# Moving the output's multiply by its reciprocal sums from VectorE to GpSimd, and four opening copies to ScalarE

## The edit

In the opening the four copies into `wrows` go from VectorE to ScalarE, behind its first copy of x; each row projection waits for its own copy, not for all four; and GpSimd's clearing of `kx` waits until VectorE has made its small marks (`rows_marked` 8). The values "1", "2" and "3" of group 0 go behind the opening's last maxima, into group 1, in the place of zero multiplies: the first call there runs pieces "3" and "2" and two zero multiplies, the second runs "1" and two zero multiplies.

In the steady part VectorE keeps the reciprocals and drops the multiply for the first 14 half sequences. ScalarE copies bank "O" to a new tile `turned_copy`, after its sixth exponential (n = 0) or its fifth (n = 2), once the reciprocals are made. GpSimd multiplies from that copy, ahead of its fourth clearing in groups with n = 0 or 2. Bank "O" is given back by the reciprocals and the copy. The last two half sequences stay on VectorE.

```diff
@@ bank_free
+            if kind == "O" and at[0] < 2 * B - 2:
+                return [(rs_made, at[0] + 1), (turned_copied, at[0] + 1)]
@@ project_rows
-                pe.wait_ge(wrows_made, 4)
+                pe.wait_ge(wrows_made, 2 * e + n + 1)
@@ later_values
-                    add_zeros(2 * len(pieces))
+                    values(V, *[piece for piece in pieces if piece[0] != "0"])
+                    add_zeros(2)
@@ tensor, opening
-            maxima(2, 7, 8)
-            values(0, "1", "2")
-            maxima(2, 9)
-            values(0, "3")
+            maxima(2, 7, 8, 9)
@@ scalar
+            def copy_turned(hf):
+                if hf >= 0:
+                    act.wait_ge(o_turned, hf + 1)
+                    if hf > 0:
+                        act.wait_ge(attn_made, hf)
+                    act.wait_ge(rs_made, hf + 1)
+                    act.activation(turned_copy[:], bank_of("O", hf), copy).then_inc(turned_copied, 1)
...
             copy_xt(0, bank_of("X", 0))
+            act.wait_ge(w_in, 16)
+            act.wait_ge(wrows_zeroed, 1)
+            for e in range(2):
+                for n in range(2):
+                    act.activation(wrows[:, n, e, :]...[:, :, 0:TERMS, :],
+                                   wqkv[...]...to_broadcast([P, 2, TERMS, D]), copy).then_inc(wrows_made, 1)
...
(n == 0)
-                    exps(G, 4, 5, 6, 7, 8, 9)
+                    exps(G, 4, 5)
+                    copy_turned(2 * b - 1)
+                    exps(G, 6, 7, 8, 9)
(n == 2)
-                    exps(G, 2, 3, 4, 5, 6, 7, 8, 9)
+                    exps(G, 2, 3, 4)
+                    copy_turned(2 * b)
+                    exps(G, 5, 6, 7, 8, 9)
@@ vector
             def normalise(hf):
                 dve.wait_ge(o_turned, hf + 1)
+                if hf > 0:
+                    dve.wait_ge(attn_made, hf)
                 ...
                 dve.reciprocal(rsum[:], ...).then_inc(rs_made, 1)
+                if hf < 2 * B - 2:
+                    return
...
-            (the four dve.tensor_scalar copies into wrows and their two waits)
@@ gpsimd
             pool.wait_ge(ident_made, 1)
+            pool.wait_ge(rows_marked, 8)
             pool.memset(kx[0][:, 2:2 * NG, :], 1.0).then_inc(rows_set, 1)
...
+            def normalise(hf):
+                ...
+                if half == 0 and b > 0:
+                    pool.wait_ge(res_made, b)
+                pool.wait_ge(rs_made, hf + 1)
+                pool.wait_ge(turned_copied, hf + 1)
+                pool.tensor_tensor(attn[...], turned_copy[...], rsum[...].to_broadcast([P, NB, 2 * HG, D]),
+                                   ALU.mult).then_inc(attn_made, 1)
...
-                clear_diagonal(G, 1, 3, 2)
+                clear_diagonal(G, 1, 3)
+                if n == 0 or n == 2:
+                    normalise(half_of(G) if G > 1 else -1)
+                clear_diagonal(G, 2)
                 split_negmax(G + LAG)
```

More of the change, by code:

```diff
@@ L171, in attention_ffn @@
         attn = sb("attn", [P, NB, C], F32)
+        turned_copy = sb("turned_copy", [P, T], F32)
         scr_q = [nc.dram_tensor(f"scr_q{u}", (H * D, TERMS, T), F32, kind="Internal").ap() for u in range(2)]
@@ L245, in attention_ffn @@
         rs_made = sem("rs_made")
+        turned_copied = sem("turned_copied")
         attn_made = sem("attn_made")
@@ L855, in _ @@
             copy_xt(0, bank_of("X", 0))
+            act.wait_ge(w_in, 16)
+            act.wait_ge(wrows_zeroed, 1)
+            for e in range(2):
+                for n in range(2):
+                    act.activation(wrows[:, n, e, :].rearrange("p (f r d) -> p f r d", f=2, d=D)[:, :, 0:TERMS, :],
+                                   wqkv[:, C * n + 32 * e:C * n + 32 * e + 32].rearrange("p (f s d) -> p f s d", f=2, d=D)
+                                   [:, :, 0:1, :].to_broadcast([P, 2, TERMS, D]), copy).then_inc(wrows_made, 1)
             first_parts()
@@ L962, in normalise @@
                 dve.wait_ge(o_turned, hf + 1)
+                if hf > 0:
+                    dve.wait_ge(attn_made, hf)
                 turned = bank_of("O", hf) if hf < 2 * B - 1 else last_out
                 dve.reciprocal(rsum[:], turned.rearrange("p (r w) -> p r w", w=VW // 2)[:, :, D]).then_inc(rs_made, 1)
-                if half == 0 and b > 0:
+                if hf < 2 * B - 2:
+                    return
+                dve.wait_ge(rs_made, hf + 1)
+                if half == 0:
                     dve.wait_ge(res_made, b)
-                dve.wait_ge(rs_made, hf + 1)
                 dve.tensor_tensor(attn[:, :, 64 * half:64 * half + 64].rearrange("p n (r d) -> p n r d", d=D),
@@ L992, in _ @@
             dve.memset(qx[0][:, 2:2 * NG, :], 0.0).then_inc(rows_set, 1)
[L993 to L1000, removed]
             low_parts()
@@ L1161, in clear_diagonal @@
                                        fill=0.0, base=0, channel_multiplier=-1).then_inc(diag_done, 1)
+            def normalise(hf):
+                half, b = hf % 2, hf // 2
+                if hf < 0:
+                    return
+                if half == 0 and b > 0:
+                    pool.wait_ge(res_made, b)
+                pool.wait_ge(rs_made, hf + 1)
+                pool.wait_ge(turned_copied, hf + 1)
+                pool.tensor_tensor(attn[:, :, 64 * half:64 * half + 64].rearrange("p n (r d) -> p n r d", d=D),
+                                   turned_copy[:].rearrange("p (n r w) -> p n r w", n=NB, w=VW // 2)[:, :, :, 0:D],
+                                   rsum[:].rearrange("p (n r) -> p n r", n=NB).unsqueeze(3)
+                                   .to_broadcast([P, NB, 2 * HG, D]), ALU.mult).then_inc(attn_made, 1)
             def add_attention(b):
```

## The program it belongs to

```python
qkv = x @ w_qkv                                   # 16 heads of 8 channels
att = softmax(causal(q @ k.T / sqrt(8)))          # per head, 512 x 512
x = layernorm(x + att @ v)
gate, up = x @ wg.T, x @ wu.T                     # hidden 384, weights are int32 / 127
x = layernorm(x + (silu(gate) * up) @ wd.T)
```

## The kernel as it stood

| | |
|---|---|
| median of 3 runs | 336.63 us |
| profiled execution | 335.88 us |
| its span | 334.1 us |
| TensorE matmul busy | 311.5 us, 93% |
| VectorE busy | 289.1 us, 87% |
| ScalarE busy | 225.2 us, 67% |
| GpSimd busy | 185.4 us, 55% |
| mean granted TensorE clock | 0.989 |

### Profiler output for the unedited kernel

How to read it: one execution, slowest core, us unless ns; L and a number is a source line. 1 busy time by engine, 2 the same in 40 slices (tenths; PEclk the granted TensorE clock), 3 DMA queues, 4 the chain that set the end, 5 groups by cost and what they waited for, 6 DMA issues and landing times. The chain is left out here.

```text
span 334.1 us, 9402 instructions
## 1 busy us (share of the span) xinstructions
PE 311.5 (93%) x2922; PEld 189.9 (57%) x2928; DVE 289.1 (87%) x1262; ACT 225.2 (67%) x441; POOL 185.4 (55%) x333
## 2 busy tenths in 40 slices
PE   7598989999999999999999999999999998999990
PEld 2243446556555655655564556556555545989980
DVE  7697878999899899989998998999899885867674
ACT  3241549788878978887887889788778984434220
POOL 7932133664483556457445735663534779787533
PEclk9799999999999999999999999999999999999997
DMA  5669314375456426544561644275200000011122
GB/s 157 240 182 335 89 42 130 94 268 155 129 188 184 142 69 256 150 137 159 198 192 36 254 131 130 94 257 151 81 2 6 16 23 2 0 55 42 34 63 63
DMA packets 33585, 41.23 MB, mean 123 GB/s; under 512 B 3072, under 2 KB 17408, under 8 KB 33536
## 3 DMA queue, kind: packets, MB, share of 16 engines
q1 hardware_dynamic: 33376, 40.38, 38.1%
q10 hardware_dynamic: 160, 0.26, 0.3%
HBM read 21.23 MB, written 18.87 MB: 120 GB/s over the span
## 5 line engine op out<-in xcount | busy, mean ns | idle before, releaser
L956 DVE CUSTOM_DVE_ANT_0 masked<-psum,mask 128x384 bf16<-128x384 f32 (+3 forms) x512 | 213.9, 486 | 17.5 <-PE psum L511 17.2
L840 ACT ACTIVATE pt<-psum 128x512 f32<-128x512 f32 x320 | 169.5, 596 | 33.4 <-PE psum L493 30.9
L1160 POOL TENSOR_SCALAR_AFFINE_SELECT pt<-pt 128x512 f32<-128x512 f32 x128 | 79.1, 637 | 90.3 <-ACT pt L840 90.1
L511 PE MATMUL psum<-kx,qx 33*128 33x384 f32 (+3 forms) x512 | 97.3, 345 | 0.6 <-issue 0.3
L534 PE MATMUL psum<-pt,vx 128*32 128x256 f32 (+2 forms) x1280 | 89.2, 386 | 1.2 <-POOL pt L1160 1.2
L493 PE MATMUL psum<-qx,kx 35*128 35x384 f32 (+3 forms) x512 | 90.2, 338 | 0.0
L511 PEld LDWEIGHTS psum<-kx,qx 33*128 33x128 f32 x512 | 59.7, 185 | 39.4 <-issue 14.4
L493 PEld LDWEIGHTS psum<-qx,kx 35*128 35x128 f32 x512 | 60.3, 185 | 16.4 <-issue 6.5
L534 PEld LDWEIGHTS psum<-pt,vx 128*32 128x32 f32 x1280 | 31.0, 108 | 34.4 <-POOL pt L1160 11.6
L956 DVE DVE_READ_ACCUMULATOR2_ANT nm<- 128x1 f32 x512 | 42.5, 83 | 0.0
L917 ACT ACTIVATE sg<-psum 128x512 f32<-128x512 f32 x24 | 14.4, 598 | 26.7 <-PE psum L740 21.7
(11 more groups left out here) (77 smaller groups left out, 292.0 us busy)
## 6 DMA issues: line engine op xcount, KB each, us to landing
scr_q<-parts SPq DMA_DIRECT2D x16, 512.0 KB, 3.8
scr_k<-parts SPq DMA_DIRECT2D x16, 512.0 KB, 5.0
qx<-scr_q SPq DMA_DIRECT2D x62, 128.0 KB, 2.6
kx<-scr_k SPq DMA_DIRECT2D x60, 128.0 KB, 2.7
xa<-L_attn_x SPq DMA_DIRECT2D x8, 256.0 KB, 3.3
res<-L_attn_x SPq DMA_DIRECT2D x8, 256.0 KB, 2.9
out<-yo SPq DMA_DIRECT2D x8, 256.0 KB, 2.3
qx<-nm_T SPq DMA_DIRECT2D x64, 8.0 KB
```

Source lines behind the costliest of these rows:

```text
L511: last = pe.matmul(bank[:, col:col + width], qx[u][at:at + KM, 2 * g + hh // 2, P * i:P * i + P].bitcast(F32R), kx[u][at:at + KM, 2 * g + ...
L840: act.activation(pt[G % 2][:, n, :], bank_of("S", G, n), ACT.Exp, scale=SM_SCALE).then_inc(exp_done, 1)
L956: dve.tensor_tensor_reduce(masked[count % 4][:, 0:width], bank[:, col:col + width], mask[:, T - width:T], -1.0, 3.0e38, ALU.add, ALU.min, ...
L1160: pool.affine_select(out=blocks, in_=blocks, pattern=[[0, HG], [1, P]], compare_op=ALU.is_ge, fill=0.0, base=0, channel_multiplier=-1).the ...
```

## Expected

TensorE was taken to bound the steady part, VectorE following, but not the opening. Opening -7.7, GpSimd's multiply +3.1 and +0.3 sum to -4.3 us from 336.6; predicted 332.2 us, range 327.5 to 336.

## On the chip

The edit saved 1.0% of the run time.

The changed kernel took 332.15 us (median of 11 runs, 330.85 to 334.94); the kernel before took 335.43 us beside it (11 runs, 335.32 to 338.92). The ratio is 0.9897, 95% interval 0.9869 to 0.9925. The forecast was 332.2 us. The profiled execution of the changed kernel took 332.81 us, with a span of 331.1 us and a granted clock of 0.991 on average.

A forecast was written before the change was run, and what follows sets the result against it.

The forecast's parts named there:

- The opening's copies: Opening: four ScalarE copies take 1.0 us, off the path; row projections start at 7.94 instead of 11.94, 4.0 us earlier.
- The forecast's 1.5 us for a clock that does not fall: Opening: at the full clock the four row projections take 3.9 us instead of 5.40, another 1.5 us gained.
- The marks and the held clearing: Opening: VectorE's marks end before 4.72, GpSimd's memsets shift by some 1.1 us; takes back perhaps 0.3 us.
- DMA: the rival: Opening: stores end only 2.5 us earlier; group 1's maxima or first loaded row maxima wait; 335.3 us, chance 0.18.
- The 5.5 us: Opening: the first reduction moves from 18.86 to about 13.4, taken whole as gain; lower end 2.5 us.
- The moved values: Meeting of opening and group 1: two VectorE idle times, 1.20 and 0.96 us, go; gain 2.2 us, ends 0.6 and 2.7.
- the opening's sum: Opening: 5.5 us from the earlier first reduction and 2.2 us from the moved values, together -7.7 us.
- VectorE's relief: Steady part: 5.9 us of work off VectorE bring nothing; the rival, up to 5.3 us gained, 323.6 us, chance 0.05.
- The steady cost: Steady part: GpSimd's multiply costs 3.1 us over six sequences and 0.3 us in the last group; ScalarE's copy costs 0.
- the ScalarE term: Steady part: 14 copies of 0.60 us hide in ScalarE's idle time or slack, cost 0; upper end 2.8 us.
- GpSimd's multiply: Steady part, n = 2: 0.74 us each, delaying the split and TensorE's turn by 0.52 us in six sequences, +3.1 us.
- The rival of a slow multiply: Steady part: GpSimd's multiply takes 2.6 us, adding 21 us, 350 us in all; decides from about 1.5 us; chance 0.06.

The follow-up runs named there:

- e2_copies: Kernel before with only the opening's four copies by ScalarE and the held clearing; group 0's values stay in place; median 335.16 us, ratio 0.9869.
- e9: e1_opening with four zero multiplies instead of two at each of the two calls that now hold values; median 331.67 us, ratio 0.9855.
- e8: Changed kernel with ScalarE copying 256 elements instead of 512 and GpSimd's multiply behind the split of the maxima; median 329.76 us, ratio 0.9809.
- e4_steady: Kernel before with only the steady part's change, ScalarE's copy and GpSimd's multiply, and the old opening; median 339.23 us, ratio 1.0097.
- e5_copy_only: Kernel before plus 14 ScalarE copies of 128 x 512 to a spare tile; VectorE keeps its multiply; median 340.62 us, ratio 1.0103.
- e10: Kernel before with VectorE's multiply cut to 8 of 256 elements in 14 of 16 halves, nothing taking over; median 334.85 us, ratio 0.9978.
- e7: Changed kernel with ScalarE copying only the 256 elements of a row that the multiply reads, not 512; median 333.9 us, ratio 0.9883.
- e6: Kernel before plus 14 GpSimd multiplies of 256 elements on spare tiles; VectorE keeps its multiply; median 343.75 us, ratio 1.0172.
- e1_opening: Kernel before with all of the opening's changes and the moved values, the steady part as before; median 330.42 us, ratio 0.9806.
- e3: Kernel before with only the moved values of group 0; median 333.47 us, ratio 0.9897.

## Looking back

### Why the prediction was right, and where it wasn't

**The time itself: met by luck.** Forecast 332.2, measured 332.15. But the forecast took 4.3 us off 336.6, the median of three runs, and beside the change the kernel before took 335.43; the change brought 3.3 us, and 3.1 between the two profiled executions. Of the 1.2 us that were missing between these two, the opening was short by 1.6 (6.1 of 7.7) and the steady part cost 0.2 less.

**The opening's copies: right, with a part of the gain from the clock.** Four copies of 64 elements took 0.68 us, not 1.0, and ended at 6.34, ahead of the first parts. The row projections began at 8.56, not 7.94, and the first reduction came at 13.68, not 13.4. The 0.3 us are TensorE's: the key projections took 2.82 us instead of 1.95. The same four instructions took 1.95 again in e2_copies, 2.49 in e9 and 3.73 in e8. The granted clock of this stretch is 1.00 in the view of all of them, but the weight loads show the pace: in the changed kernel they start 0.86 us apart at first and 0.43 apart from about 8 us on, and the row projections of the kernel before, at a granted clock of 0.50, went 0.85 apart. So the first matmuls went at the pace of the lower clock, for a time that differs from execution to execution; why the view doesn't show it stays open. The row projections then took 3.60 us where 3.9 had been forecast, at the full pace. The forecast's 1.5 us for a clock that does not fall was borne out from the other side: in e4_steady and e5_copy_only, with the old opening, the granted clock stayed 1.00 from 12 to 17 us, the row projections took 3.70 us instead of 5.40, and the first reduction came at 17.16 and 16.70 instead of 18.86. In both it fell later instead, to 0.50 from 30 to 42 us, and cost more there: 18.00 and 18.51 us from the first turn to the second, against 10.30 before.

**The marks and the held clearing: right.** 0.16 us instead of 2.58. The Trainium skill ("SBUF — State Buffer", section "SBUF: two separate sides") has VectorE and GpSimd lock a shared pair of ports for a whole instruction; these two rows agree. VectorE's `parts` (L942, now L963), which read PSUM, took 3.1 us in the mean behind the four copies and 0.69 each now, the first at 8.53 beside GpSimd's memset of 8.43 to 11.96: undisturbed, as the prediction expected.

**DMA: the rival fell, all but 0.4 us.** The reads moved by 2.0 us only, as the rival had it, but from 17 to 60 us no wait of TensorE for these rows is on record: the slack that spoke against the rival was there. The other half of it, the loaded row maxima, shows once: 0.44 us at 30.69 (0.35 in e9), where the kernel before has none. The 5.5 us came whole at the first turn of e9 (27.64 to 22.16), which is the largest such difference. Over all profiled executions the first turn stands at 25.48 to 27.64 with the old opening (six kernels) and at 22.16 to 23.69 with the new one (six), and the pace of the first matmuls and the clock from 12 to 17 us make most of the spread.

**The moved values: right in size.** 2.27 us alone, and in e9, at the undisturbed clock, the opening's sum reached the forecast's -7.7. In the profiled execution of the changed kernel it was -6.1, mainly for the fall of the clock from 38 to 42 us, which no term of the prediction held.

**VectorE's relief: right but for a small rest.** Forecast 0, measured 0.7 us for 3.6 of the 5.9 us of work (e10); in proportion the whole would bring 1.2 us, an estimate. The rival had 5.3. In the changed kernel VectorE's wait for TensorE grew from 10.1 to 16.3 us. Below it stands TensorE's own wait:

```profile
DVE masked L977 <- PE psum L515: 16.3, 28, 1.0
...
PE psum L479 <- POOL nm_parts L1168: 2.3, 11, 0.2
```

**The steady cost: right in sum, wrong in its mechanism.** Forecast +3.1 and +0.3; measured +3.2. But TensorE's wait for the split was to grow by some 0.5 us once a sequence, and it fell, from 2.9 to 2.3 us in all, from 0.32 to 0.23 at the turn in n = 2. The step that failed is the ScalarE term: "In n = 2 the copy lies before 0.84 us of idle time in which ScalarE waits for TensorE, and hides." I took 0 for both places, and it is the whole cost.

The changed kernel at the end of a group with n = 2, ScalarE, then TensorE at the place that matters:

```profile
120.31 0.62 ACT L857 ACTIVATE turned_copy<-psum 128x512 f32<-128x512 f32 x1
120.79 2.10 ACT L842 ACTIVATE pt<-psum 128x512 f32<-128x512 f32 x4
...
123.69 2.29 ACT L842 ACTIVATE pt<-psum 128x512 f32<-128x512 f32 x4 [0.80 <-PE psum L497]
```

```profile
121.13 0.49 PE L497 MATMUL psum<-qx,kx 35*128 35x128 f32 x3
121.47 0.50 PE L515 MATMUL psum<-kx,qx 33*128 33x384 f32 x2
121.90 0.53 PE L538 MATMUL psum<-pt,vx 128*32 128x384 f32 x4
```

The copy is followed at once by four exponentials. The idle time of 0.80 us that I had read as cover comes behind all four, when the first of them has long been held up. That first one, of scores 5, frees the PSUM bank of maxima 7: in `GROUP_TURNS` (L92) "m7" stands seven turns behind "s5". Seen by itself it took 0.63 us from 120.79, to 121.42, and the maxima started at 121.47. Before, these maxima and the scores beside them ran together:

```profile
126.17 0.38 PE L493 MATMUL psum<-qx,kx 35*128 35x128 f32 x2
126.23 0.38 PE L511 MATMUL psum<-kx,qx 33*128 33x384 f32 x1
...
126.61 0.53 PE L534 MATMUL psum<-pt,vx 128*32 128x384 f32 x4
```

Before, the maxima began 0.06 us behind the scores, and the values followed 0.44 us after the scores' start. After, the maxima began 0.34 us behind the scores, and the values followed after 0.77 us: a third of a microsecond in which TensorE had one stream instead of two. No wait of TensorE is recorded for it, since other matmuls were still running: its list of waits is blind to the loss, and in the list of its weight loads the waits of the maxima for ScalarE are 6.3 us both before and after. e5 shows that the copy alone causes the loss, and e7 that its length decides; that it acts through this exponential is read from the bank order and from the 0.05 us between the exponential's end and the maxima's start. In n = 0 the pair is scores 6 and maxima 8, and what follows these maxima starts 0.56 us behind them instead of 0.32.

Copy and multiply don't add up, since the maxima that are late anyway give the split its time. That is my reading, not tested by itself, of why the 0.15 us of the multiply alone (e6, in n = 2: 7.63 against 7.48) vanish beside the copy.

**GpSimd's multiply: right in place, mis-sized.** The view by line, changed kernel:

```profile
L1189 POOL TENSOR_TENSOR attn<-turned_copy,rsum 128x256 f32<-128x256 f32 x14 | 8.8, 629 | 0.0
L857 ACT ACTIVATE turned_copy<-psum 128x512 f32<-128x512 f32 x14 | 8.5, 607 | 0.0
```

629 ns, not 740, which by the forecast's own sum would be a delay of 0.41 us for each of six; the multiply alone showed 0.15, and TensorE's wait at that turn grew by as much (0.32 to 0.47). The sum had counted one gap in GpSimd's queue, the 0.22 us ahead of the fourth clearing. There is a second: before, that clearing ended at 129.79 and the split started at 129.94, while in e6 the split starts as the clearing ends. The Trainium skill's 1.96 for GpSimd against VectorE ("GPSIMD Engine Reference", section "Elementwise — side-by-side cycle accounting") is measured at 2048 elements and doesn't carry over to this pair of 256: 629 against 424 ns is 1.48, VectorE reading PSUM and GpSimd the copy. The rival of a slow multiply, from 1.5 us on, fell with it.

So the steady cost was met by two wrong terms that cancel, which is luck: 3.1 us forecast for GpSimd, where the multiply alone costs 1.0 and nothing beside the copy, and 0 for ScalarE, where the copy alone costs 3.3. The 3.3 lie above the forecast's upper end for that term, 2.8. The wrong term also hid what was worth knowing: a copy of half the length would have cost nothing (e7).

### What to carry to other kernels

An instruction put into a queue is hidden by the idle time that comes before the next thing somebody needs, not by the idle time that the queue shows later: follow the very next instruction to the buffer that it frees, and see who takes that buffer. Where an engine runs two streams side by side, compare the starts of the two as well as its waits, because a stream that comes late can cost time without a wait on record. Reading which of two engines waits for the other told nearly rightly what relief of VectorE is worth, and cutting the work out altogether is a cheap way to test it; what was worth having here is the opening alone, as in e1_opening.

### What the runs showed of the hardware that I had not expected

The granted clock fell to half in the middle of the steady part, in some executions and not in others of the same work. e2_copies, in the columns of the earlier trace rows, and its turns:

```profile
94.00:98.00 4.00, 3.68 (x44) 2.10 (x40) 4.00 (x18) 3.62 (x8) 1.70 (x4) 0.99 0.75 270
98.00:104.00 6.00, 6.00 (x51) 3.01 (x48) 4.86 (x25) 3.49 (x7) 2.29 (x5) 0.50 0.64 172
```

```profile
95.57 0.30 PE L475 MATMUL psum<-identf,nm_parts 128*128 128x128 f32 x1 [0.32 <-POOL nm_parts L1150]
106.21 0.33 PE L475 MATMUL psum<-identf,nm_parts 128*128 128x128 f32 x1
```

That group took 10.64 us instead of 7.59: one fall costs 3.05 us, nearly the change's whole gain. The profiled executions of e2, e3 and e7 have four such falls in the steady part, all in groups that take 7.54 to 7.60 us otherwise, and these took 10.62 to 10.64 each; the fall in the opening of e1 cost 3.05 us as well. I don't know what sets them off; TensorE was busy for 3.68 of the 4 us ahead of this one. It is why the length of a group in an undisturbed stretch decided these experiments, and not the total time alone.
